# Softmax sums of a two-layer attention decoder: the fourth probability tile of three groups summed by GpSimd and VectorE instead of TensorE

**Trace summary.** How to read it: one execution, slowest core, us unless ns; L and a number is a source line. 1 busy time by engine, 2 the same in 40 slices (tenths; PEclk the granted TensorE clock), 3 DMA queues, 4 the chain that set the end, 5 groups by cost and what they waited for, 6 DMA issues and landing times.

```text
span 246.3 us, 3613 instructions; the slowest of 8 cores (243.4 to 246.3 us)
## 1 busy us (share of the span) xinstructions
PE 235.5 (96%) x1198; PEld 147.6 (60%) x1198; DVE 184.7 (75%) x268; ACT 145.1 (59%) x268; POOL 141.4 (57%) x154
## 2 busy tenths in 40 slices
PE   7989999999999999999999999998999999999991
PEld 7768878754454445438788887653544444468850
DVE  2477899978769899966862378958489898767864
ACT  3455653087678788761963451486578577715632
POOL 2089997139289961944780056049398905908263
PEclk9999999999999999999999999999999999999997
DMA  7997799374960050579157389775000000000004
GB/s 150 287 343 256 161 204 210 77 165 97 254 212 3 7 166 3 170 177 265 72 122 170 82 185 201 186 163 53 3 3 2 1 5 0 0 3 1 0 1 170
DMA packets 12122, 28.50 MB, mean 116 GB/s; under 512 B 4421, under 2 KB 4679, under 8 KB 11208
## 3 DMA queue, kind: packets, MB, share of 16 engines
q1 hardware_dynamic: 12104, 28.28, 45.0%
HBM read 14.44 MB, written 1.05 MB: 63 GB/s over the span
## 4 chain that ended last, share of the span: by engine, by line
PE 84%; DMA 7%; DVE 2%; SPq 2%; POOL 2%; ACT 1%; issue 1%; POOLq 0%; ACTq 0%
PE g L1278 16%; PE g L1454 14%; PE o_acc L1361 11%; PE x L1335 11%; PE g L1315 9%; PE x L1413 9%; PE s_acc L1377 6%; DMA q_stack<-neg_rows 4%; DMA prob<-xT 3%; PE x L1577 1%; PE x L1562 1%; SPq L372 1%; PE x L1443 1%; PE x L1428 1%; PE x L1436 1%
## 5 line engine op out<-in xcount | busy, mean ns | idle before, releaser
L961 DVE TENSOR_REDUCE neg_max<-x 128x2 f32<-128x1024 f32 x64 | 75.5, 1214 | 16.8 <-PE x L1335 16.7
L750 ACT ACTIVATE prob<-g 128x512 f32<-128x512 f32 x112 | 60.8, 595 | 25.0 <-PE g L1454 24.2
L1454 PE MATMUL g<-q_stack,k_stack 98*128 98x512 f32 x128 | 46.8, 439 | 1.9 <-DMA q_stack<-neg_rows 1.7
L1454 PEld LDWEIGHTS g<-q_stack,k_stack 98*128 98x128 f32 x128 | 21.3, 187 | 36.7 <-ACT prob L750 23.0
L1335 PE MATMUL x<-k_stack,q_stack 96*128 96x512 f32 x128 | 38.5, 402 | 0.0
L530 POOL TENSOR_TENSOR acc<-prob 128x512 f32<-128x512 f32 x16 | 21.0, 1340 | 25.0 <-PE s_acc L1377 13.1
L530 POOL TENSOR_TENSOR acc<-res,prob 128x512 f32<-128x512 f32 x16 | 21.9, 1399 | 22.1 <-PE s_acc L1377 12.9
L1361 PE MATMUL o_acc<-prob,values 128*32 128x512 f32 x224 | 29.8, 604 | 0.0
L1335 PEld LDWEIGHTS x<-k_stack,q_stack 96*128 96x128 f32 x128 | 23.2, 189 | 6.7 <-DVE neg_max L961 1.8
L1278 PE MATMUL g<-x_hi,w_hi 128*128 128x512 f32 x48 | 19.5, 405 | 1.3 <-POOL w_lo L500 0.9
L1278 PE MATMUL g<-x_hi,w_lo 128*128 128x512 f32 x48 | 18.8, 391 | 0.0
(11 more groups left out here) (189 smaller groups left out, 449.5 us busy)
## 6 DMA issues: line engine op xcount, KB each, us to landing
k_stack<-prob SPq DMA_DIRECT2D x42, 128.0 KB, 2.3
q_stack<-o_hi SPq DMA_DIRECT2D x16, 128.0 KB, 2.4
q_stack<-acc SPq DMA_DIRECT2D x14, 128.0 KB, 2.4
prob<-xT SPq DMA_DIRECT2D x4, 256.0 KB, 6.0
prob<-a_wq SPq DMA_DIRECT2D x4, 256.0 KB, 9.2
acc<-rotary SPq DMA_DIRECT2D x2, 512.0 KB, 8.4
res<-rotary SPq DMA_DIRECT2D x2, 512.0 KB, 11.1
raw<-a_wv SPq DMA_DIRECT2D x1, 1024.0 KB, 8.1
```

Of the source, the lines that this page charges most:

```text
L750: act.activation(p_tile(layer, n)[:, c], G[i % NG][:, :], ACT.Exp, scale=SCALE).then_inc(g_evac, 1)
L961: dve.reduce_max(neg_max[:, a % 2, col:col + 2], X[n % NX][:, :].rearrange("p (t k) -> p t k", t=2), AX.X, negate=True).then_inc(x_done, 1)
L1454: pe.matmul(g_bank(("score", layer, n, c))[:, :], k_stack[0:98, slot, P * kt:P * kt + P], q_stack[0:98, slot, :], start=True, stop=True).t ...
```

**Old kernel.**

| | before |
|---|---|
| device time, median of 3 runs | 248.19 us (246.97 to 263.59) |
| profiled execution, its time | 248.11 us |
| profiled execution, span of its slowest core | 246.3 us |
| TensorE matmul busy | 235.5 us, 96% |
| VectorE busy | 184.7 us, 75% |
| ScalarE busy | 145.1 us, 59% |
| GpSimd busy | 141.4 us, 57% |
| chain that ended last | TensorE 84%, DMA 7%, VectorE 2%, GpSimd 2% |
| of the chain, sums at line 1377 | 6% |

**Reference program.**

```python
scores = jnp.einsum('bhqd,bhkd->bhqk', qh, kh) / jnp.sqrt(jnp.float32(HD))
attn = jax.nn.softmax(scores, axis=-1)
out = jnp.einsum('bhqk,bhkd->bhqd', attn, vh)
...
x = _layernorm(x + attention_0(x))
x = _layernorm(x + attention_1(x, ctx))
x = _layernorm(x + feed_forward(x))
```

**Modification.** In three groups, layer 0 group 0 and layer 1 groups 0 and 1 (`SHARED`), the call of `sums` over the fourth probability tile is left out. The fourth tiles of heads 0 and 1 are added to `acc` by GpSimd, behind its third tiles. Those of heads 2 and 3 are added by VectorE in step `kt == 0` of the next group, behind that step's two reductions. The call over `acc` stays where it is, starts the sum afresh, and waits for all four additions. ScalarE waits for the additions before it reuses the fourth tile's buffer.

```diff
+SHARED, POOL_FOURTH = ((0, 0), (1, 0), (1, 1)), 2
+FULL = ((0, 0), (0, 2), (1, 0), (1, 1), (1, 2))
...
+def all_added(layer, g):
+    return g == ALL_ADDED or (layer, g) in SHARED
+
+def fourth_heads(layer, g):
+    return range(POOL_FOURTH, NC) if (layer, g) in SHARED else range(NC)
...
 # GpSimd, attention, behind the third tiles of a group
+                    if (layer, g) in SHARED:
+                        for c in range(POOL_FOURTH):
+                            pool.wait_ge(g_evac, GI["score", layer, KT * g + KT - 1, c] + 1)
+                            pool.wait_ge(acc_added, acc_count(q, 2, c))
+                            pool.tensor_tensor(acc[:, c], acc[:, c], p_tile(layer, KT * g + KT - 1)[:, c],
+                                               ALU.add).then_inc(acc_fourth, 1)
                     between(g)
...
 # ScalarE, attention, before it writes a probability tile again
-                            if g3 == ALL_ADDED and kt3 == KT - 1:
+                            if all_added(layer, g3) and kt3 == KT - 1:
                                 if c == 0:
                                     act.wait_ge(o_full, q3 + 1)
-                                act.wait_ge(acc_full, NC * layer + c + 1)
+                                if c in fourth_heads(layer, g3):
+                                    act.wait_ge(acc_full, full_count(layer, g3, c))
+                                else:
+                                    act.wait_ge(acc_fourth, fourth_count(layer, g3, c))
...
 # VectorE, attention
                     if s < H:
                         reduce(layer, s, 0)
                         reduce(layer, s, 1)
+                    if kt == 0 and (layer, g - 1) in SHARED:
+                        for c in fourth_heads(layer, g - 1):
+                            add_fourth(layer, g - 1, c)
                     if g and kt == 1:
                         take_sums(layer, g - 1)
...
 # TensorE, weighted
                 last.then_inc(o_full, 1)
-                if g == NGRP - 1 or g == ALL_ADDED:
+                if g == NGRP - 1 or all_added(layer, g):
                     return
 
                 pe.wait_ge(negmax_ready, NGRP * layer + min(g + 2, NGRP))
                 sums(p_tile(layer, n), True, False).then_inc(p_used, 1)
...
 # TensorE, sum_rest
-                if g == ALL_ADDED:
+                if all_added(layer, g):
 
-                    pe.wait_ge(negmax_ready, NGRP * (layer + 1))
-                    pe.wait_ge(acc_full, NC * (layer + 1))
+                    pe.wait_ge(negmax_ready, NGRP * layer + min(g + 2, NGRP))
+                    pe.wait_ge(acc_full, full_count(layer, g, NC - 1))
+                    if (layer, g) in SHARED:
+                        pe.wait_ge(acc_fourth, fourth_count(layer, g, POOL_FOURTH - 1))
                     return sums(acc, True, True)
```

More of the change, by code:

```diff
@@ L88, in dve_count, with full_count, fourth_count @@
     return layer * sum(heads) + sum(heads[:g]) + c - pool_heads(g) + 1
+def all_added(layer, g):
+    return g == ALL_ADDED or (layer, g) in SHARED
+def fourth_heads(layer, g):
+    return range(POOL_FOURTH, NC) if (layer, g) in SHARED else range(NC)
+def full_count(layer, g, c):
+    past = sum(len(fourth_heads(*p)) for p in FULL[:FULL.index((layer, g))])
+    return past + c - fourth_heads(layer, g)[0] + 1
+def fourth_count(layer, g, c):
+    return POOL_FOURTH * SHARED.index((layer, g)) + c + 1
 def used_count(layer, n):
-    return layer * (STEPS - 2) + n + 1 - (n >= KT * ALL_ADDED + KT - 1)
+    past = [KT * g + KT - 1 for g in range(NGRP) if all_added(layer, g)]
+    before = STEPS - 1 - len([g for g in range(NGRP) if all_added(SELF, g)]) if layer else 0
+    return before + n + 1 - len([m for m in past if m <= n])
 def small_count(layer, t):
@@ L239, in decoder @@
         p_used, acc_added, acc_finished = sem("p_used"), sem("acc_added"), sem("acc_finished")
-        acc_full = sem("acc_full")
+        acc_full, acc_fourth = sem("acc_full"), sem("acc_fourth")
         o_full, o_copied, s_full, s_read = sem("o_full"), sem("o_copied"), sem("s_full"), sem("s_read")
```

**After the run.** The edit cost 5.7% of the run time.

| | before | after |
|---|---|---|
| device time, median of 5 runs | 247.33 us (246.46 to 263.59) | 261.69 us (261.31 to 271.59) |
| ratio, after to before | | 1.0572, 95% interval 1.0522 to 1.0621 |
| span of the slowest core, profiled execution | 246.3 us | 264.9 us |
| spans of all cores, same executions | 243.4 to 246.3 us | 253.8 to 264.9 us |

The change costs 5.7%, 14.1 us on 247.3; the forecast was 5.2 us. The profiled execution took longer than most (266.65 us), so the timelines are read on a core of it with a short span, core 5 (254.6 us), and the clock on core 3 (256.7 us).

What follows compares the result with a forecast made beforehand. The prediction took TensorE to bound the attention stages (96% busy). Delays of the call over `acc` in three groups, less vanished waits, 1.1 + 1.1 + 3.3 - 0.3 = +5.2 us on 248.2, gave 253.4 us, range 250.2 to 256.0.

Steps and rivals of the forecast that it cites:

- the calls are worth 2.7 us at most: Three removed calls of sums over the fourth probability tile, about 0.9 us each after pipelining, save at most 2.7 us.
- TensorE would stall in the first layer's first group: Call over `acc` waits for VectorE's additions, ending at 68.1: 1.9 us stall against 0.9 us saved, 1.1 us later.
- the second layer's first group has the same order of work and so the same price: Second layer's first group: the call over `acc` comes another 1.1 us later, an estimate.
- the second group's call would begin 3.3 us late, later still if GpSimd slows VectorE: Second layer's second group: VectorE is already late, so with two additions the call begins at 194.1, 3.3 us late.
- nothing behind absorbs a delay of TensorE: After the late calls, score, maximum, DMA and the next group follow TensorE, so the delays count in full.
- The 0.3 us that the forecast took back for vanished waits: Behind the calls, perhaps 0.3 us comes back from waits for reductions that vanish.
- the sum: Delays of the three groups less the returned waits: 1.1 + 1.1 + 3.3 - 0.3 = +5.2 us on 248.2.

**Why the prediction was wrong.**

The direction was right (slower was forecast as slightly likelier than no change), the size was not. The kernel takes 5.7% longer, 14.1 us, where 5.2 us was forecast with 256.0 us as the upper end. The main cause of the measured loss is that TensorE waits for VectorE's and GpSimd's additions. Its three waits are 1.6, 3.0 and 4.4 us, and they throw TensorE's clock to its lower level for some microseconds afterwards. By the runs the loss divides so:

| part | how measured | us |
|---|---|---|
| three calls of sums gone | calls removed, nothing added: ratio 0.992 | -2.0 |
| waits for the additions | stalls filled with products of their own length (ratio 1.0319), less the run above | +9.9 |
| TensorE's lower clock | changed kernel (1.0572) less the run with filled stalls | +6.3 |
| sum | | +14.2 |

Each part is uncertain by some 2 us. The sum meets the measured 14.1 us by construction, since each row starts where the one above ends.

The forecast had a delay of the call over `acc` for each group. Measured from the weighted product of the step before (4.84 us before the change in all three groups), the calls came later by:

| group | forecast | changed kernel | with GpSimd's fourth additions left out |
|---|---|---|---|
| first layer, first group | 1.1 us | 1.05 us (5.89 us) | 1.07 us (5.91 us) |
| second layer, first group | 1.1 us | 2.41 us (7.25 us) | 1.07 us (5.91 us) |
| second layer, second group | 3.3 us | 4.39 us (9.23 us) | 3.30 us (8.14 us) |
| together | 5.5 us | 7.85 us | 5.44 us |

- **That the calls are worth 2.7 us at most** was right as a bound: 2.0 us. With the calls removed and nothing added, the call over `acc` came 0.8 us sooner in two groups, but 0.2 us in the second layer's second, where TensorE met other waits instead.
- **That TensorE would stall in the first layer's first group**, since VectorE's two additions stand behind the step's two maximum reductions, was right in kind and size. A stall of 1.9 us was forecast, 1.6 us measured. With the additions moved ahead of the reductions this stall went to 0.3 us or less.
- **That the second layer's first group has the same order of work and so the same price** failed. The order in VectorE's list is the same, but GpSimd starts that group later. Its own fourth additions ran from 174.94 to 177.45 (core 5 of the changed kernel, as below) and VectorE's began at 175.96, so the two took 2.64 us instead of 1.28, and the stall was 3.0 us. The call came 2.4 us later where 1.1 was forecast. With GpSimd's fourth additions left out, the pair took 1.28 us, the stall was 1.64 us and the delay 1.1 us.
- **That the second group's call would begin 3.3 us late, later still if GpSimd slows VectorE**, was right in mechanism, but the slowing was given no price, and it came. The call was 4.4 us late. VectorE's two additions took 2.37 us here: GpSimd's next work, which its fourth additions had pushed back, ran from 194.19 to 197.11 beside them. With the fourth additions left out the pair took 1.28 us and the delay was the forecast 3.3 us. With this group left as before, the kernel lost 2.15% instead of 5.7%.
- **That nothing behind absorbs a delay of TensorE** was right: the three calls came 7.9 us later, and with the stalls filled, so that the clock stays up, the kernel lost 3.2%, 7.9 us. The 0.3 us that the forecast took back for vanished waits does not show.
- **The step that failed most is one that the sum left out**: every price in it was taken from rows at the full clock. The mean granted clock is 0.986 to 1.000 before and 0.961 to 0.989 after. At the lower level the same call of sums takes 1.94 us rather than 1.07, and the same pair of scores 1.22 rather than 0.73. With TensorE kept busy through the same waits the clock stayed at 0.991 to 0.999, and the kernel lost 3.2% instead of 5.7%. The Trainium skill, "TensorE: Matmul & The Clock Gate", section "Part 1: The HAM clock gate", says that the array's clock is halved after idleness and restored by sustained work. The traces agree with it: in the attention stages the clock fell at or behind waits of TensorE, and was back some 3 to 10 us later. The same page, section "HAM oscillation — how this bites in real kernels", tells of a kernel that waits for its DMAs again and again and starts at the lower clock behind each wait; here the waits were for other engines, and a forecast with three stalls in it should have carried a term for it.

So of the 9.0 us by which the forecast fell short of the parts above, 6.3 are the clock and 2.7 the other terms: 2.4 us of additions slowed by GpSimd, and the 0.3 us. Both parts of the error come from one habit: each engine's rows were added up as if the other engines and the clock stayed as they were in the trace of before. The effects are not independent. The longer stalls brought the clock down more surely, so a slower addition is paid for twice. Leaving out GpSimd's fourth additions shortened the stalls by 2.4 us and gave back 5.7 us.

**What to carry to other kernels.**

Work that is moved off the busiest engine is worth its busy time only if its result is there when that engine comes for it. Look where the moved work stands in the other engine's list, what stands ahead of it, and what it pushes back: here GpSimd's two additions moved its next work on to VectorE's additions, which took 1.1 us longer for it. Price a stall of TensorE as its length plus the stretch at the lower clock behind it: here 9 us of waits cost some 16 us. When a theory is about the clock, fill the wait with idle products and make sure that they end when the wait does, since a filling that overshoots looks like a refutation.

**What the runs showed of the hardware.**

- **The clock falls by chance as well as by length.** In one execution of the changed kernel it fell behind the stall of 4.4 us on all eight cores, behind the stall of 3.0 us on seven of them, not on core 5, and behind none of the seven stalls of 1.6 to 1.7 us in the first layer. A short stall is no safeguard: in the profiled executions of the kernel without GpSimd's fourth additions and of the one with the last group as before, it fell behind 3 of 24 stalls of 1.6 us. It is not the stall alone that is slow: on core 3 TensorE was busy from 178 us to about 186 us at 0.50.
- **An addition on VectorE with both operands in SBUF can wait through several of GpSimd's.** Alone it takes 0.68 us. It took 2.04 us when begun (175.96) within the first of GpSimd's two fourth additions, and ended 0.55 us after the second (177.45). It took 4.1 us when GpSimd was in the first of three additions in a row. The Trainium skill, "SBUF — State Buffer", section "SBUF: two separate sides", states that VectorE with two SBUF inputs and a GpSimd instruction that reads SBUF share a port pair that one instruction holds to its end. The traces agree that VectorE is blocked and not merely slowed, since both additions ended some 0.6 us behind GpSimd's last; neither got its turn between GpSimd's instructions. In the second group of the second layer, where an addition and the low part of the output on VectorE (0.99 and 1.77 us) ran beside GpSimd's work, the delay went both ways: GpSimd's two fourth additions took 3.40 us there, against 2.51 us in the group before.
